# Expert tiles tabled in seven parts, with later batches' attention and half of the output stages between them

## What was changed

The kernel is written anew around the tiles. Before the first tile only batches 0 and 1 are normalised and routed. Batches 2 to 7 are normalised, split, transposed by DMA and routed one by one while tiles run, and the tile table is made in seven parts: the first for batches 0 and 1, then one for each further batch, each giving the tiles that are already full. Attention works on pairs of batches, sixteen tiles long each, in small pieces between the products of the tiles; the attention output goes to a DRAM buffer. Of the 32 output stages of 256 tokens, sixteen run beside tiles 60 to 70, the other sixteen behind the last tile. The router uses three bf16 parts of its weights on the transposed fp16 halves, in place of f32. The diff, cut to its core (the functions called hold the same arithmetic as before, on other tiles):

```diff
-    GB = 4
-    NG = B // GB
+    PAIRS = B // 2
+    PT_ = 2 * TPB
+    def ready(batches):
+        return NS if batches == B else BTILES * batches - (E - 1)
+    PARTS = [(0, 2)] + [(b, 1) for b in range(2, B)]
+    SEGMENTS = [(0 if p == 0 else ready(b), ready(b + k)) for p, (b, k) in enumerate(PARTS)]
+    A0 = 1
+    BESIDE = dict(zip(range(60, 71), (1, 1, 2, 1, 1, 2, 2, 1, 2, 1, 2)))
+    NST = NT // 2
+    TRING = 6
...
+        def base(b):
+            return 1 if b == 2 else TPB * (b - 2)
+        def pair_at(t):
+            a, u = divmod(t - A0, 16)
+            return (a, u) if 0 <= a < PAIRS else (None, None)
...
+            def load_tile(t):                      # SyncE
...
+                    sp.wait_ge(s_tables, p + 1)
+                    sp.wait_ge(s_sct[b % 2], sct_count(b))
...
+                row = sp.value_load(rowoff[0:1, t:t + 1], min_val=0, max_val=TRASH)
+                if t >= 2:
+                    sp.wait_ge(s_gu, 2 * (t - 1))
+                    sp.wait_ge(s_idx, t - 1)
+                sp.dma_start_transpose(XG[q].rearrange("p c k t -> p (c k) t"), sorted_dram[ds(row, TS), 0:META // 2].bitcast(fp16)
+                                       ).then_inc(s_rows[q], 16)
...
+            statistics(0, 0)                       # VectorE
...
+            halves_lo(1, 1)
+            choose(0, 0)
+            choose(0, 1)
+            slots(0, 0)
+            slots(0, 1)
+            scales()
+            for c in range(NCH // 2):
+                lo(c)
+            tables(0)
+            fold_bias(0)
+            for c in range(NCH // 2, NCH):
+                lo(c)
+            for t in range(FIRST_SLOT, 0):
+                for a, j in conv_at(t):
+                    convert(a, j)
+            for t in range(NS):
...
+                if (b := batch_at(t, 2)) is not None:
+                    choose(b - 1, 0)
+                if (b := batch_at(t, 3)) is not None:
+                    slots(b - 1, 0)
+                    slots(b - 1, 1)
+                if (b := batch_at(t, 4)) is not None:
+                    tables(b - 1)
+                for k in stages_at(t - 1):
+                    gated(k)
+                hidden(t, 0)
+                for ca, cj in conv_at(t):
+                    convert(ca, cj)
...
+                hidden(t, 1)
...
+                hidden_lo(t, 0)
+                hidden_lo(t, 1)
+                for k in stages_at(t):
+                    ffn(k)
...
-            gate_up(0, 0, 0)                       # TensorE
-            with pe.Fori(0, (NS - 3) // 2) as i:
-                for q in range(2):
-                    t = i * 2 + 1 + q
-                    gate_up(t, 1 - q, i + q)
-                    down(t - 1, q)
...
-            with pe.Fori(0, B - LB) as b:
-                attention_out(b, XC, WE[:, ds(b, 1)])
+            held = None
+            for t in range(NS):
+                w = gate_up(t)
+                a, u = pair_at(t)
+                if u == 1:
+                    swap_max(2 * a)
+                if u == 2:
+                    probs_transposes(2 * a)
+                if u in (3, 9):
+                    for j in range(2):
+                        weighted_sums(2 * a + u // 6, j)
...
+                if u == 5:
+                    fold(a + 1)
+                if u == 6:
+                    scores(2 * a + 1)
+                if u == 11:
+                    out_fold(2 * a)
+                if u is not None and u >= 12:
+                    for m in (0, 1):
+                        attention_out(a * PT_ + (u - 12) * 4 + m)
+                if (b := batch_at(t, 1)) is not None:
+                    for j in range(BT, TPB):
+                        router(b * TPB + j)
+                if t:
+                    down(t - 1, held)
...
+                held = w
+            down(NS - 1, held)
```

More of the change, by code:

```diff
@@ L81, in recurrent_attention_moe @@
     CH = KC * F
-    assert CH == FC * D and NS % 2 == 1 and E == BPG
+    assert CH == FC * D
     NCH = 3 * E
-    LOADS = 2 + 1 + 2 * KC + 2 + 2 * GB
+    RG = T + TS
+    TRASH = E * RG
+    META = 2 * D
+    ROW = META + 4
     FAR = -3.0e38
[L86 to L100, removed]
@@ L247, in recurrent_attention_moe @@
[L247 to L256, removed]
-        raw_slot = WR[:, NCH * 2 * CH:(NCH + 1) * 2 * CH].bitcast(fp32)
-        room = (pieces(XX, of + B * D, 2 * TQ - 1) + pieces(AT, 0, 3) + pieces(raw_slot, 0, 2)
-                + [W[:, :, :] for W in (Wq, Wk, WqT, WkT)])
@@ L289, in recurrent_attention_moe @@
-        psBe = PS[0:B, 2, 0:D]
+        TEMP = WR[:, NCH * 2 * CH:(NCH + 1) * 2 * CH].bitcast(fp32)
+        XN = [view(ME if b == 1 else XNR, 0, [TPB, D]) for b in range(B)]
+        PX = [view(PXR, q * QB * D, [QB, D]) for q in range(2)]
+        XS = view(XSR, 0, [PT_, ROW], fp16)
+        XSf = view(XSR, 0, [PT_, ROW // 2])
+        XT = view(XTR, 0, [PT_, KC, P])
+        XTflat = view(XTR, 0, [PT_, D])
+        RR = [view(RING, q * D, [2, KC, P], fp16) for q in range(4)]
+        RC = [view(RING, (4 + q) * D, [2, KC, P], fp16) for q in range(2)]
@@ new lines, in batch_at, with conv_at, stages_at @@
+        def batch_at(t, step):
+            for b in range(2, B):
+                if base(b) + step == t:
+                    return b
+            return None
+        def pair_at(t):
+            a, u = divmod(t - A0, 16)
+            return (a, u) if 0 <= a < PAIRS else (None, None)
+        def conv_at(t):
+            a, u = divmod(t - A0 + 3, 16)
+            return [(a, 4 * u + k) for k in range(4)] if a < PAIRS and u < 4 else []
+        FIRST_SLOT = A0 - 3
+        def stages_at(t):
+            done_ = sum(BESIDE.get(k, 0) for k in range(t))
+            return range(done_, done_ + BESIDE.get(t, 0))
@@ L593, in _, with load_x @@
-            for h in TH:
-                step(B - 1, h, results=False, inputs=False)
-            sp.wait_ge(s_ost[TQ - 1], B * 16)
+            def load_x(b, k):
+                j = b * TPB + k * BT
+                if b >= 2:
+                    was = 0 if b == 2 else b - 1
+                    sp.wait_ge(s_lo, blk(was, k) + 1)
+                    sp.wait_ge(s_xst[k], (2 if b == 2 else b) * 16)
+                sp.dma_start(XN[b][:, k * BT:(k + 1) * BT, :], x_t[:, j:j + BT, :]).then_inc(s_x[2 * (b % 2) + k], 16)
@@ new lines, in store_xn, with load_quarters @@
+            def store_xn(b, k):
+                j = b * TPB + k * BT
+                sp.wait_ge(s_nrm, blk(b, k) + 1)
+                sp.dma_start(xn_t[:, j:j + BT, :], XN[b][:, k * BT:(k + 1) * BT, :]).then_inc(s_xst[k], 16)
+            def load_quarters(n, j):
+                m = n * QT + j
+                a = n // 2
+                for k in range(NBLK):
+                    sp.wait_ge(s_xst[k], (2 * a + 2) * 16)
+                if m >= 2:
+                    sp.wait_ge(s_pxc, m - 1)
+                else:
+                    sp.wait_ge(s_zero, 16)
+                sp.dma_start(PX[m % 2], xn_q[a, :, :, j, :]).then_inc(s_pxl[m % 2], 16)
@@ new lines, in _ @@
+            for m, src in enumerate((bq_in, bt_in)):
+                dst = brow[:, :] if m else BE[0]
+                sp.dma_start(dst, src.rearrange("(a n) -> a n", a=1).broadcast_to([P, D])).then_inc(s_cl, 16)
+            sp.wait_ge(s_zrow, 1)
+            filler(slice(TRASH, TRASH + TS), zrowf)
+            for b in range(2):
+                for k in range(NBLK):
+                    store_xn(b, k)
+                    for j in range(BT):
+                        router_transpose((b * NBLK + k) * BT + j)
@@ new lines, in _ @@
+            for k in stages_at(NS - 2):
+                store_out(k)
+            for k in stages_at(NS - 1):
+                store_out(k)
+            for k in range(NBESIDE, min(NBESIDE + TRING, NST)):
+                load_inputs(k)
+            for k in range(NBESIDE, min(NBESIDE + TRING, NST)):
+                load_results(k)
+            for k in range(NBESIDE, NST):
+                store_out(k)
+                if k + TRING < NST:
+                    load_inputs(k + TRING)
+                    load_results(k + TRING)
@@ L598, in _ @@
+            for q in range(TRING):
+                sp.wait_ge(s_ost[q], RINGS.count(q) * 16)
         @block.gpsimd
@@ L794, in blocks @@
-            def blocks(grp):
-                for q in range(2):
-                    block_steps(0, grp, q, prefetch=not grp, first=not q)
-                if not grp:
-                    copy_projection(0)
-                with act.Fori(0, BPG // 2 - 2) as i:
-                    for q in range(2):
-                        block_steps(i + 1, grp, q, prefetch=not grp)
-                if not grp:
-                    copy_projection(1)
-                for q in range(2):
-                    block_steps(BPG // 2 - 1, grp, q, more=not q)
-                keep(BPG - 1, grp, 1)
@@ new lines, in first_expert @@
+            def first_expert(k):
+                yg, xr, sr = STG[RINGS[k]]
```

(242 more changed lines are left out.)

1751 lines of the change are left out of this document (860 added, 891 removed).

## The program it belongs to

```python
xn = _layernorm(x)                     # x: 8 batches x 1024 tokens x 256, f32
# additive attention, 16 heads; every sum and softmax over s runs over the 1024 tokens of one batch
mixed_q = xn @ Wq + bq;  mixed_k = xn @ Wk + bk
q_w = softmax((mixed_q @ Wqa + bqa) * scale, axis=1)
pooled_q = einsum('bsh,bshd->bhd', q_w, mixed_q)
mixed_qk = mixed_k * pooled_q
k_w = softmax((mixed_qk @ Wka + bka) * scale, axis=1)
pooled_k = einsum('bsh,bshd->bhd', k_w, mixed_qk)
s = (pooled_k * mixed_q) @ Wt + bt + mixed_q
# mixture of 8 experts (256 -> 512 -> 256), the two best per token
top_vals, top_idx = top_k(xn @ router_w, 2)
combine = softmax(top_vals), spread over the experts chosen
ffn = sum_e combine_e * ((silu(xn @ w1_e) * (xn @ w3_e)) @ w2_e)
out = x + s * silu(ffn)
```

## Where the time went without the edit

| | |
|---|---|
| Timed runs, median | 999.71 us |
| Profiled execution, its own time | 997.69 us |
| Its span in the trace | 995.8 us |
| TensorE (PE) busy | 812.0 us, 82% |
| VectorE (DVE) / ScalarE (ACT) / GpSimd (POOL) busy | 520.2 / 401.4 / 347.3 us |
| DMA moved | 147.02 MB, mean 148 GB/s |

### One profiled run, no edit

The page is one execution under the profiler, slowest core; times in us unless marked ns, Lnnn a source line. Parts: engine busy times, 40 slices in busy tenths (PEclk is TensorE's granted clock), DMA queues, the critical chain, the costliest instruction groups (busy, mean ns, idle before and its releaser), DMA issues.

```text
span 995.8 us, 23310 instructions
## 1 busy us (share of the span) xinstructions
PE 812.0 (82%) x6527; PEld 682.5 (69%) x6533; DVE 520.2 (52%) x1308; ACT 401.4 (40%) x647; POOL 347.3 (35%) x462
## 2 busy tenths in 40 slices
PE   1777730767638999999999999999999999956566
PEld 1564320764327888888888888888888888844443
DVE  4775664775634544444444444444444444437777
ACT  3673351443411443444343444343444343434444
POOL 1000577737763122222222222222222222234445
PEclk9757675555769999999999999999999999978999
DMA  9866236855675333323232323232322222449996
GB/s 325 305 216 233 76 133 204 288 171 178 214 227 165 58 70 90 89 64 85 68 90 69 90 63 85 68 90 70 89 63 63 69 69 70 136 138 358 382 371 213
DMA packets 198140, 147.02 MB, mean 148 GB/s; under 512 B 104328, under 2 KB 185248, under 8 KB 197984
## 3 DMA queue, kind: packets, MB, share of 16 engines
q1 hardware_dynamic: 176576, 98.57, 34.7%
q0 software_dynamic: 12960, 35.54, 10.0%
q10 hardware_dynamic: 8576, 12.58, 3.6%
HBM read 64.95 MB, written 63.07 MB: 129 GB/s over the span
## 4 chain that ended last, share of the span: by engine, by line
PE 61%; POOL 12%; issue 9%; DMA 8%; DVE 5%; SPq 3%; ACT 1%; ACTq 1%; POOLq 0%; DVEq 0%
PE PS L1454 38%; PE PS L1468 18%; POOL sorted_dram L648 10%; DMA xn_both_ways<-xt_dram 3%; PE PS L1373 2%; DMA xn_both_ways<-_attn_hidden_states_dram 2%; PE PS L1351 1%; DMA sorted_dram<-work,gcol 1%; PE PS L1363 1%; POOL xn_both_ways L687 1%; DMA xn_both_ways<-y_dram 1%; DVE xn_both_ways L1258 1%; SPq L563 1%; DVE work L996 1%; PE PS L1507 1%
## 5 line engine op out<-in xcount | busy, mean ns | idle before, releaser
L1454 PE MATMUL PS<-xn_both_ways,weights 128*128 128x256 f16 x3408 | 385.2, 273 | 2.3 <-DMA xn_both_ways<-sorted_dram 2.3
L1454 PEld LDWEIGHTS PS<-xn_both_ways,weights 128*128 x3408 | 334.2, 98 | 42.2 <-issue 2.8
L1211 DVE SCALAR_TENSOR_TENSOR xn_both_ways<-PS,sc,xn_both_ways 128x512 f32<-128x512 f32 x142 | 106.6, 750 | 241.8 <-ACT xn_both_ways L836 240.3
L836 ACT ACTIVATE xn_both_ways<-PS,sc 128x512 f32<-128x512 f32 x142 | 97.6, 687 | 289.2 <-PE PS L1454 289.2
L1468 PE MATMUL PS<-weights,xn_both_ways 128*128 x1704 | 197.6, 273 | 0.4 <-DVE xn_both_ways L1216 0.4
L1468 PEld LDWEIGHTS PS<-weights,xn_both_ways 128*128 128x128 f16 x1704 | 166.6, 98 | 20.0 <-issue 0.7
L668 POOL DMA_INDIRECT y_dram<-xn_both_ways,gcol x142 | 136.4, 961 | 84.8 <-POOL gcol L664 60.2
L648 POOL DMA_INDIRECT sorted_dram<-work,gcol x128 | 132.2, 1033 | 49.3 <-issue 35.7
L664 POOL CAST gcol<-idxf 128x2 uint32<-128x2 f32 x71 | 13.2, 185 | 337.9 <-ACT xn_both_ways L846 329.9
L1216 DVE TENSOR_TENSOR xn_both_ways<-xn_both_ways 128x512 f16<-128x512 f32 x142 | 97.4, 686 | 6.2
L840 ACT CAST xn_both_ways<-xn_both_ways 128x512 f16<-128x512 f32 x142 | 87.1, 613 | 22.1 <-DVE xn_both_ways L1211 22.1
(11 more groups left out here) (216 smaller groups left out, 653.6 us busy)
## 6 DMA issues: line engine op xcount, KB each, us to landing
xn_both_ways<-y_dram SPq DMA_DIRECT2D x64, 256.0 KB, 4.8
weights<-in_L_ffn_w_dram ACTq DMA_DIRECT2D x24, 512.0 KB, 6.7
xn_both_ways<-_attn_hidden_states_dram SPq DMA_DIRECT2D x16, 512.0 KB, 6.4
xs_dram<-work SPq DMA_DIRECT2D x16, 512.0 KB, 3.8
work<-xs_dram SPq DMA_DIRECT2D x16, 512.0 KB, 4.3
xt_dram<-xn_both_ways SPq DMA_DIRECT2D x8, 1024.0 KB, 8.1
out_dram<-xn_both_ways SPq DMA_DIRECT2D x32, 256.0 KB, 5.4
xn_both_ways<-_attn_hidden_states_dram SPq DMA_DIRECT2D x28, 256.0 KB, 4.8
```

Source lines behind the costliest of these rows:

```text
L836: a.activation(SG[:, 2 * h:2 * h + 2, :], PS[:, 2 * h:2 * h + 2, 0:TS], ACT.Silu, scale=sc[:, 2:3]).then_inc(s_sg, 1)
L1211: v.scalar_tensor_tensor(SG[:, 2 * h:2 * h + 2, :], PS[:, 2 * h:2 * h + 2, TS:2 * TS], sc[:, 6:7], SG[:, 2 * h:2 * h + 2, :], ALU.mult, AL ...
L1454: last = t_.matmul(psGU[f][:, m, :], WR[:, ds(w + at, P)], XG[q][:, xl, kc, :], start=n == 0, stop=n == 3 * KC - 1)
```

## Expected

TensorE was taken to bound the middle of the kernel and almost nothing else: first tile 142, tiles 557, moved work 160, stalls 30 and tail 57 sum to 946, plus 4 for timed runs: 950 us, range 908 to 992.

## Timing with the edit

The kernel now needs 14.0% more time.

The change made the kernel slower: 1140.26 us median (1138.42 to 1144.64) against 1000.25 us of the kernel before, ratio 1.140 with a 95% interval of 1.136 to 1.144. The forecast was 950 us.

A forecast was written before the change was run, and what follows sets the result against it.

The forecast's parts named there:

- the work that moves: Between the tiles: TensorE takes over projections, scores, weighted sums, folds, transposes and routing of six batches, 160 us, little hidden.
- the rest, put at 45: Between the tiles: folds, transposes and routing of six batches on TensorE, some 45 us.
- 30 us of stalls between the tiles: In the tiles: VectorE's statistics, choices and tables come before its share of a tile; 30 us allowed.
- the way to lose: In the tiles: SyncE's transposes and VectorE's in-order chains add about 1 us a tile, about 1,020 us; slower given 0.10.
- 57 us behind the last tile: Tail: 16 of 32 stages stay, paid by bytes: half of 123 us, less a little for inputs loaded early.
- the first tile at 142 us: Ahead of the tiles: only two of eight batches prepared, so the first matmul comes at 142 us, 174 us earlier.
- 946 us of the sum: Whole kernel: 142 + 557 + 160 + 30 + 57 = 946 us.
- The 4 us put on top for a timed run: Whole kernel: timed runs lie 4 us above the span, making 950 us.

## Review

### Why the prediction was wrong

The kernel became slower because the tiles stretched by 303 us, from 560.5 to 863.9, while the first tile came only 151.5 us earlier and the end became only 10 us shorter. TensorE's busy time explains 181 us of the stretch, and 123 us are waits, some 85 of them for transfers that SyncE issues in order or for the adds behind its transposes. Leaving out three in four of the attention's DMA transposes, with VectorE's adds behind them, took 53.5 us off (1086.75 us); asking for the tail's inputs two stages later took 29.7 us off (1110.59 us); both together 90.8 us (1049.46 us).

- **Near in size: the work that moves.** The forecast had 71 tiles of 7.85 us and 160 us of other TensorE work between them. A tile that holds no other work still takes 7.86 us (in the kernel before the tiles took 560.5 us and not 557, as the last down product ends at 876.3 us), and of the 181 us more of busy time 28 are gate and up products at a lower clock, which leaves 153. That the total came so near is in part luck: projections, scores and weighted sums took 102 us in place of 117, and the rest, put at 45 with no row for it, some 50. Wrong was to add this work to the path as if it alone set the pace. Leaving out half of the output projections, 28 us of TensorE, moved the kernel by 4 us: there SyncE issued four transposes a tile into two buffers, each buffer came free by an add on VectorE, and the next rows and the router's transposes stood behind them in SyncE's queue. This ring, 14.8 to 17.6 us a turn where such a tile needs 11.32 us of TensorE, set the pace.
- **Wrong: 30 us of stalls between the tiles.** It was estimated from VectorE's busy share, 43% in the tiles before, and busy share says nothing of order. There were 123 us of waits and 28 us of lower clock. The forecast named SyncE's transposes and VectorE's in-order chains as the way to lose, with about 1 us more per tile; the mechanism was right and its size too small, 151 us in place of 30 being 1.7 us per tile more. VectorE's order alone was not the cause: with its adds behind the tile's own products the kernel took 1136.3 us, 4 us less, and the waits moved to the scores and the router.
- **Wrong: 57 us behind the last tile.** It was half of the old tail, on the ground that bytes pay for it. It took 110 us at 202 GB/s. SyncE stored a stage and then stood until that store had landed, since the next loads go into the same buffers; a stage took some 7 us, 5 us of it the store. With the loads two stages later the same bytes went at 266 GB/s in 84 us. What keeps those 84 us above 57 was not taken apart; 26 us pass between the last product and the first store of that loop in the kernel after, and a fixed start does not halve with the number of stages. With all 32 stages behind the tiles the new tail takes 207 us, where the old order took 119.5.
- **Mis-sized: the first tile at 142 us.** It came at 164. ScalarE issued the 24 weight loads itself and was free at 38.6 us; after that each of the four half batches of 512 tokens went through squares of the weights, halves, four transposes and router products one after the other, 13 us each, and the last router product ended at 91.8 us. Choices and slots took until 107 us. The low halves, started then and put at 36 us, took 44 us with the first table among them, and eight transposes in two buffers with the first row load another 14.

The missing terms are 22 us ahead of the tiles, 117 in them and 53 behind: 192 us, the distance from 946 us of the sum to the span of 1138. The 4 us put on top for a timed run were 2 (1140.23 us against a span of 1137.9 in the same execution).

What stays open: with the tail mended and those transposes left out the kernel is still 49 us slower than before, at 802 us of tiles. Halving the projections there gave 13.5 us, so TensorE's work is part of the rest; the router's and the quarter loads' waits (20.0 and 19.6 us in that run) were not taken away one by one. Nor did a run have more than two buffers for the attention's transposes, which would tell the wait for a free buffer from the time that SyncE needs to issue a transpose. And SyncE's longest waits between 164 and 981 us were others: 176.5 us ahead of row loads for GpSimd's row numbers of an earlier tile (L663), and 73.3 us ahead of stores of normalised rows for VectorE (L911). All that follows in its queue stands behind these too; what they cost the kernel, no run shows.

A queue of its own for the attention's transposes was not tried. The Trainium skill, on the page "DMA: Bandwidth & Descriptors", section "Silent corruption: two transposing streams in flight at once", says that transposes issued from two engines must not be in flight together, as each can spoil the other's result; no run here shows it.

### What to carry to other kernels

Work that is woven between the steps of a full engine costs its busy time and its place in every in-order queue that it passes; check for each queue (SyncE above all) what stands behind a wait, and draw the ring of buffers that leads back to it. A loop that stores a buffer and next refills that same buffer waits for the store to land (here 5 of some 7 us a stage, at 202 GB/s); refill the one that was stored two turns ago (266 GB/s). And half of a tail can't be read off the old one if its order is new.

### What the runs showed of the hardware that was not expected

A transpose costs its issuer: SyncE's queue was held some 1.2 us for each transpose of 128 rows of 512 fp16 values (L418, L426), and 0.47 us for a plain load of 256 KB in the tail (L481, L488). In a row of transposes the issue thus sets the pace, one in 1.3 us. Rows of the chain at the start of the kernel after, three issues and the landing behind them:

```profile
72.01 1.20 SPq L418
73.30 1.21 SPq L418
74.60 1.22 SPq L418
75.91 2.45 DMA half_transposes<-halves
```

The Trainium skill's page "DMA: Bandwidth & Descriptors", section "Issuing engines are not separate DMA queues", calls the time to start a DMA usually small beside the DMA itself; the plain loads agree (0.47 us beside medians of 3.2 to 5.6 us to landing), the transposes don't: 1.2 us beside 2.45 us is half of it, and the measurement decides.
